# A gated feed-forward block beside top-k attention: its three GpSimd operations one to a tile, and its down projection two tiles later

## The chip, the cores and the metric

One NeuronCore of a Trainium2 chip runs the whole program. The metric is the device time of one execution in microseconds (us); the time before is the median of three runs. A core has TensorE (PE, matrix multiply; PEld is its weight load), VectorE (DVE), ScalarE (ACT), GpSimd (POOL) and SyncE (SP, which only issues transfers), each with its own queue of instructions, worked off in order. They meet at semaphores.

## The reference

Four transformer layers run one after the other over x of shape (4, 512, 256). The change is in the second half of the last layer. Cut to what matters there:

```python
# L3, for each of the 4 sequences (b), 16 heads of width 16
q = (h @ w_q + b_q).reshape(B, L, H, D)
kv = (ctx @ w_kv + b_kv).reshape(B, Lc, 2, H, D)
scores = einsum('bqhd,bkhd->bhqk', q, k) / sqrt(D)
top_s, top_i = top_k(scores, 16)
attn = softmax(top_s)
o = sum of attn * v at top_i;  x = x + gate * (o @ w_co + b_co)
# the gated feed-forward block
u = ln(x) @ w_m1 + b_m1
a, b = u[..., :1024], u[..., 1024:]
x = x + gate * (silu(a) * b @ w_m2 + b_m2)
```

## The kernel before

`top_layer` works on 4 phases (p, one for each sequence) of 64 tiles. A tile is one head's scores of 128 queries against 512 keys, 128x512 in fp32. The tiles are counted through as i, and c = i % 64 is the place in the phase. Every engine has its own loop over i, written out by hand, and at place c of it a `filler` puts in the other work: the projections for the next sequence (c up to 15), and for the sequence before, p - 1, the output projection (15 to 21) and the feed-forward block (22 to 62). In the last round of the loop, p = 4, there are no tiles left and only the feed-forward block of the fourth sequence runs.

A tile goes through the engines like this:

- TensorE, round i: `scores(i + 2)` into one of three banks S (L1740; it waits for `exponentials(i - 1)`), `transposes(i - 3)` of the finished weights pn into T (L1747; waits for `difference(i - 3)`), every fourth round `products` of four tiles with the values into O (L1752), every sixteenth round `tokens` (L1784, into A), then the filler.
- VectorE, `tile(i)`: the eight greatest of a row (L2444), the second removal of the tile before (L2431), the first removal (L2449), the scaled maximum nmax (L2450), the next eight (L2452); at some places `normalised` (L2459, L2463), then the filler.
- ScalarE, round i: `exponentials(i)` from S into probs (L991; waits for nmax and for `difference(i - 2)`), `turned(i - 3)` from T (L1003; waits for its transposes), the filler, `second_exponentials(i)` (L996; waits for the second removal of i, which VectorE does in tile i + 1), and every sixteenth round the copy of O (L1010).
- GpSimd, round i: `difference(i)` of the two exponentials into pn (L614; waits for `second_exponentials(i)`), then its filler.

The feed-forward block has 8 half steps j (NH = 8), each over three places. TensorE's `up(n, k)` (L1858) makes the gate half (n = 2j) at place 27 + 3j into bank T and the up half (n = 2j + 1) at 28 + 3j and 29 + 3j into bank A. ScalarE's `up_out` takes the gate half at place 27 + 3j with a tanh into `curve` (L1044) and a copy with bias into `gate_in` (L1045), and the up half at 29 + 3j into `ups` (L1040). `curve`, `gate_in` and `ups` have two buffers each, so the tanh of half step j waits until `hid` of half step j - 2 is there. GpSimd's `gated(j)` at 30 + 3j makes of them silu(a) * b, in three operations that each wait for the one before: an add (L629), a multiplication in place (L631), and the one that writes `hid` (L633). TensorE's `down` (L1869) takes all of `hid`, 4 row tiles t in 2 parts each, at places 52 to 59; its first instruction waits for all 8 `hid`. VectorE's `ffn_added` adds bias (L2510), multiplies by the gate (L2512) and adds to x (L2517), at places 55, 57, 59 and 61. GpSimd stores the finished sequence at place 62.

The waits of `up_out`, and where it comes in ScalarE's round:

```python
if j >= 2:
    act.wait_ge(hid_ready.handle, hid_ready.at(L, f, j - 1))
act.activation(curve[:, j % 2, :], X[0][:, :], ACT.Tanh, bias=hbias[:, j:j + 1], scale=0.5)
...
exponentials(i)
turned(i - LAG)
filler(p, c)
second_exponentials(i)
```

Of the kernel before, what the change touches and what calls it, by code (L numbers as in the profile page):

```python
# [26 lines left out]
ALU = mybir.AluOpType  # L27
# [107 lines left out]
def four_layers(nc, ins, out):  # L135
    ctx = ExitStack()
    with ctx:
# [295 lines left out]
        def up_at(n):  # L433

            return 27 + (2 * n + 1) * 3 // 4
# [66 lines left out]
        def _(pool):  # L502
# [103 lines left out]
            def top_layer(L):  # L606

                def difference(i):

                    if i >= 3:  # L610

                        pool.wait_ge(pT_psum.handle, pT_psum.before(L, i - 2))
                    pool.wait_ge(exp_ready.handle, exp_ready.before(L, i + 1))
                    pool.tensor_tensor(pn[:, i % 3, :], probs[:, i % 2, :], probs2[:, i % 2, :], ALU.subtract).then_inc(pn_ready.handle, 1)  # L614

                def context_values(b, pair):

                    bo = BCOLS[L]["qkv2"] + 2 * C
                    v = vzs[b % 2][:, 2 * pair:2 * pair + 2, :, 0:D]
                    pool.wait_ge(v_out.handle, v_out.before(L, 2 * b + pair + 1))  # L620
                    pool.tensor_tensor(v, v, BB[:, bo:bo + C].rearrange("p (o h d) -> p o h d", o=1, d=D).to_broadcast([P, 2, H, D]),
                                       ALU.add).then_inc(v_ready.handle, 1)

                def gated(f, j):

                    e = curve[:, j % 2, :]
                    pool.wait_ge(up_raw.handle, up_raw.at(L, f, j + 1))
                    pool.sem_inc(passed, 1)
                    step.did(pool.tensor_scalar(e, e, 1.0, None, ALU.add))  # L629
                    step.wait()  # L630
                    step.did(pool.tensor_tensor(e, e, gate_in[:, j % 2, :], ALU.mult))  # L631
                    step.wait()
                    pool.tensor_tensor(hid[:, j, :], ups[j % 2], e, ALU.mult).then_inc(hid_ready.handle, 1)  # L633

                for i in range(-TILES - 4, (B + 1) * TILES):
                    p, c = i // TILES, i % TILES
                    if c == 22 and p >= 1:
                        rstd_at(L, ffn_ln(p - 1))
                    if c == 60 and 0 <= p + 2 < B:
                        rstd_at(L, query_ln(p + 2))  # L640
                    if 0 <= p < B:
                        difference(i)
                    if c == 12 and 0 <= p + 1 < B:
                        context_values(p + 1, 0)
                    if c == 14 and 0 <= p + 1 < B:
                        context_values(p + 1, 1)
                    for j in range(NH):
                        if c == up_at(2 * j + 1) + 1 and p >= 1:
                            gated(p - 1, j)
                    if c == 62 and p >= 1:  # L650
                        b = p - 1
                        pool.wait_ge(x_done.handle, x_done.at(L, b, 1))
                        pool.dma_start(out[b * NT:(b + 1) * NT].rearrange("t p c -> p t c"),
                                       x_all[:, b * NT:(b + 1) * NT, :]).then_inc(stored, 16)
                    if c == TILES - 1:
                        step.reset()
# [461 lines left out]
        def _(pe):  # L1118
# [610 lines left out]
            def top_layer(L):  # L1729
# [132 lines left out]
                def down(f, t, part):  # L1862
                    if part == 0:
                        if t == 0:
                            pe.wait_ge(hid_ready.handle, hid_ready.at(L, f, NH))
                        if t >= 2:
                            pe.wait_ge(ffn_read.handle, ffn_read.at(L, f, t - 1))
                    for j in range(4 * part, 4 * part + 4):
                        x = mm(X[t % 2][:, 0:C], hid[:, j, t * P:(t + 1) * P], w(L, "w2", j), start=j == 0, stop=j == NH - 1)  # L1869
                    if part:  # L1870
                        x.then_inc(ffn_psum.handle, 1)

                def filler(p, c):
                    if 0 <= p + 1 < B:
                        if c == 0:
                            if p >= 2:
                                pe.wait_ge(ffn_read.handle, ffn_read.at(L, p - 2, NT))
                            elif p >= 0:
                                pe.wait_ge(v_out.handle, v_out.before(L, 2 * p + 2))
                            ln_turn(query_ln(p + 1))  # L1880
                        if 2 <= c < 6:
                            queries(p + 1, (c - 2) // 2, c % 2)
                        if 6 <= c < 10:
                            keys(p + 1, (c - 6) // 2, c % 2)
                        if 10 <= c < 14:
                            values(p + 1, c - 10)
                    if p >= 1:
                        if c == 15:
                            attended(p - 1)
                        if 17 <= c < 21:  # L1890
                            project_out(p - 1, c - 17)
                        if c == 25:
                            pe.wait_ge(out_read.handle, out_read.before(L, 2 * p))
                            ln_turn(ffn_ln(p - 1))
                        for h in range(4 * NH):
                            if c == 27 + h * 3 // 4:
                                up(p - 1, h // 2, h % 2)
                        if 52 <= c < 60:
                            down(p - 1, (c - 52) // 2, c % 2)

                pe.wait_ge(out_read.handle, out_read.before(3, 2 * B))
                pe.wait_ge(w_rest.handle, w_rest.before(3, 1))
# [109 lines left out]
        def _(dve):  # L2012
# [408 lines left out]
            def top_layer(L):  # L2421
# [98 lines left out]
                def filler(p, c):  # L2520
                    if p >= 1:
                        if c == 16:
                            attended(p - 1)
                        if c in (19, 21):
                            projected(p - 1, c // 2 - 9)
                        if c == 22:
                            stats(p - 1)
                        if c == 23:
                            applied(ffn_ln(p - 1), p - 1)
                        if c == 26:  # L2530
                            turned_out(ffn_ln(p - 1), p - 1, 2)
                        if c in (55, 57, 59, 61):
                            ffn_added(p - 1, (c - 55) // 2)
                    if 0 <= p + 1 < B and c == 1:
                        turned_out(query_ln(p + 1), p + 1, 1)
                    if 0 <= p + 2 < B:
                        if c == 60:
                            stats(p + 2)
                        if c == 61:
                            applied(query_ln(p + 2), p + 2)  # L2540
# [240 lines left out]
```

## Time and profile before

| what | value |
|---|---|
| median of 3 runs | 3715.59 us (3714.23 to 3717.11) |
| the profiled execution | 3713.26 us |
| its span, first to last instruction | 3711.5 us |
| mean granted TensorE clock | 0.914 |
| busy: TensorE, VectorE, ScalarE, GpSimd | 89%, 53%, 42%, 17% of the span |

The profile is of one execution. "Busy" is the time in which an engine's instructions run; a wait is idle time. The granted clock is the share of full speed that TensorE had. The top-k phases take about the last 930 us of the span: the tiles run to 3625, the fourth feed-forward block alone to the end.

### The profile page before, as it was taken

How to read it: one execution, taken by the hardware profiler on the slowest of the kernel's cores; microseconds unless marked ns; L12 is line 12 of the kernel's file. 1: busy time of each engine (PE TensorE's matmuls, PEld its weight loads, DVE VectorE, ACT ScalarE, POOL GpSimd, SP SyncE). 2: the span in 40 equal slices, each digit the busy share in tenths (PEclk: the TensorE clock that was granted, in tenths of full speed). 3: DMA queues.
4: the chain of work that ended last, by engine and by line, in shares of the span. 5: the costliest groups of instructions: out<-in, count | busy, mean ns of one | idle time of the engine just before them, and what ended most of it. 6: DMA issues, size and time to landing. Idle time of an engine off the chain costs nothing.

```text
span 3711.5 us, 44762 instructions
## 1 busy us (share of the span) xinstructions
PE 3290.1 (89%) x16744; PEld 1668.3 (45%) x16744; DVE 1963.2 (53%) x4360; ACT 1558.6 (42%) x2634; POOL 614.8 (17%) x548
## 2 busy tenths in 40 slices
PE   7999898998799999799999899877779999999996
PEld 3333344334455555434334433445555544544444
DVE  3556443563112222356655466313348997988972
ACT  1444434454222112144444444412326766665652
POOL 1000000000000000000000000001004446454464
PEclk8999999999799999899999999978879999988798
DMA  2000000000200000100000000020000000000000
GB/s 94 1 7 7 1 1 1 7 1 1 104 6 6 6 0 8 75 1 7 7 1 1 4 4 1 1 105 1 1 7 6 1 7 1 7 1 7 1 1 12
DMA packets 11431, 46.76 MB, mean 13 GB/s; under 512 B 1376, under 2 KB 5728, under 8 KB 9568
## 3 DMA queue, kind: packets, MB, share of 16 engines
q1 hardware_dynamic: 10656, 42.00, 3.0%
q8 instruction: 126, 2.06, 0.2%
q0 software_dynamic: 576, 2.10, 0.2%
q14 instruction: 73, 0.60, 0.1%
HBM read 42.00 MB, written 2.10 MB: 12 GB/s over the span
## 4 chain that ended last, share of the span: by engine, by line
PE 71%; DVE 10%; ACT 8%; POOL 5%; issue 4%; DMA 1%; another core or an unknown queue 0%; SPq 0%; DVEq 0%; POOLq 0%; ACTq 0%
PE S L1256 14%; PE O L1270 6%; PE A L1946 5%; PE S L1740 4%; ACT pT L753 3%; PE A L1233 3%; PE T L1956 3%; PE S L1233 2%; PE T L1747 2%; PE O L1752 2%; PE T L1367 2%; PE T L1311 2%; PE T L1357 2%; PE A L1357 1%; PE A L1367 1%
## 5 line engine op out<-in xcount | busy, mean ns | idle before, releaser
L753 ACT ACTIVATE pT<-S 128x512 f32<-128x512 f32 x1024 | 558.0, 596 | 922.5 <-PE S L1256 921.4
L2144 DVE TENSOR_REDUCE negmax<-S 128x1 f32<-128x512 f32 x512 | 353.4, 690 | 720.1 <-PE A L1233 569.7
L614 POOL TENSOR_TENSOR pn<-probs 128x512 f32<-128x512 f32 x256 | 324.5, 1271 | 400.6 <-ACT probs L996 391.6
L1256 PE MATMUL S<-W 32*128 32x512 f32 x1024 | 347.1, 659 | 48.9 <-ACT pT L753 47.4
L1256 PE MATMUL S<-stk 32*128 32x512 f32 x1024 | 345.4, 645 | 46.4 <-ACT pT L753 44.7
L2144 DVE TENSOR_REDUCE negmax<-A 128x1 f32<-128x512 f32 x512 | 348.4, 681 | 0.0
L1233 PE MATMUL S<-stk 32*128 32x512 f32 x512 | 305.8, 678 | 12.8 <-DVE negmax L2144 6.1
L1233 PE MATMUL A<-stk 32*128 32x512 f32 x512 | 305.9, 678 | 0.0
L1233 PE MATMUL S<-W 32*128 32x512 f32 x512 | 292.8, 652 | 5.3 <-issue 4.1
L1233 PE MATMUL A<-W 32*128 32x512 f32 x512 | 293.6, 653 | 0.0
L1003 ACT ACTIVATE pT<-T 128x512 f32<-128x512 f32 x256 | 152.9, 597 | 159.0 <-PE T L1747 156.6
L1747 PEld LDWEIGHTS T<-ident,pn 128*128 128x128 f32 x1024 | 118.6, 152 | 222.8 <-issue 159.4
L996 ACT ACTIVATE probs<-tmp,nmax 128x512 f32<-128x512 f32 x256 | 184.8, 722 | 71.9 <-DVE tmp L2431 71.1
L2444 DVE MAX8 top<-S 128x8 f32<-128x512 f32 x256 | 175.6, 686 | 61.6 <-PE S L1740 60.3
L545 POOL TENSOR_SCALAR rstd<-mv 128x4 f32<-128x4 f32 x37 | 8.4, 228 | 1190.6 <-DVE mv L2187 1046.7
L1256 PEld LDWEIGHTS S<-W 32*128 32x128 f32 x1024 | 112.1, 188 | 208.0 <-ACT pT L753 118.5
L1256 PEld LDWEIGHTS S<-stk 32*128 32x128 f32 x1024 | 112.3, 184 | 205.9 <-ACT pT L753 129.5
L991 ACT ACTIVATE probs<-S,nmax 128x512 f32<-128x512 f32 x256 | 176.3, 689 | 46.4 <-POOL pn L614 23.2
L1747 PE MATMUL T<-ident,pn 128*128 128x128 f32 x1024 | 185.4, 308 | 5.8 <-ACT pT L1003 5.8
L1740 PE MATMUL S<-stk,W 32*128 32x512 f32 x256 | 165.6, 730 | 24.1 <-ACT probs L991 23.4
L2452 DVE MAX8 top<-tmp 128x8 f32<-128x512 f32 x256 | 178.0, 695 | 0.0
L2449 DVE MATCH_REPLACE8 tmp<-top,S 128x512 f32<-128x512 f32 x256 | 174.1, 680 | 0.0
(390 smaller groups left out, 5874.5 us busy)
## 6 DMA issues: line engine op xcount, KB each, us to landing
W<-in_w SPq DMA_DIRECT2D x4, 2048.0 KB, 13.0
cx<-in_ctxT SPq DMA_DIRECT2D x12, 512.0 KB, 3.8
W<-in_w SPq DMA_DIRECT2D x1, 4358.0 KB, 14.4
W<-in_w SPq DMA_DIRECT2D x1, 3328.0 KB, 16.4
stk<-in_pw SPq DMA_DIRECT2D x2, 1536.0 KB, 6.7
W<-in_w SPq DMA_DIRECT2D x1, 3072.0 KB, 14.9
stk<-in_pw SPq DMA_DIRECT2D x1, 2304.0 KB, 9.2
x_all<-in_x SPq DMA_DIRECT2D x4, 512.0 KB, 14.2
```

The lines of the kernel that those rows point to most:

```text
L614: pool.tensor_tensor(pn[:, i % 3, :], probs[:, i % 2, :], probs2[:, i % 2, :], ALU.subtract).then_inc(pn_ready.handle, 1)
L753: act.activation(hT[:, i % 8, :], S[i % 2][:, :], ACT.Exp, scale=QSC).then_inc(exp_ready.handle, 1)
L991: act.activation(probs[:, i % 2, :], S[i % NS][:, :], ACT.Exp, bias=nmax[:, c:c + 1], scale=QSC).then_inc(s_free.handle, 1)
L996: act.activation(probs2[:, i % 2, :], rest[:, 1, i % 2, :], ACT.Exp, bias=nmax[:, c:c + 1], scale=QSC).then_inc(exp_ready.handle, 1)
L1233: mm(F[i % 2][:, :], q[rows(r), g, t * P:(t + 1) * P], k[rows(r), g, :], start=True, stop=True).then_inc(first_psum.handle, 1)
L1256: mm(S[i % 2][:, :], k[rows(r), g, t * P:(t + 1) * P], q[rows(r), g, :], start=True, stop=True).then_inc(second_psum.handle, 1)
L1270: x = mm(O[rows(r), :], vzs[p % 2][:, t, head(G * (gg % 4) + r), :], hT[:, (G * s + r) % 8, :], start=t == 0, stop=t == NT - 1)
L1740: mm(S[i % NS][:, :], q[rows(r), g, t * P:(t + 1) * P], k[rows(r), g // 2, :], start=True, stop=True).then_inc(scores_ready.handle, 1)
L1747: x = pe.transpose(T[0][:, k * P:(k + 1) * P], pn[:, j % 3, k * P:(k + 1) * P], ident[:, :])
L1946: x = mm(A[i % 2][:, :], W[:, o:o + P], comb[k], start=k == 0, stop=k == 3)
L2144: dve.tensor_reduce(negmax[:, gg % 2, t, row:row + 1], F[i % 2][:, :], AX.X, ALU.max, negate=True).then_inc(max_ready.handle, 1)
L2452: step.did(dve.max(tp[:, 8:16], r1))
```

## The change

The three operations of `gated` become three functions for three places: the add stays at 30 + 3j, the first multiplication goes to 31 + 3j (`curved`), the one that writes `hid` to 32 + 3j (`multiplied`). `down` goes from places 52 to 59 to places 54 to 61, `ffn_added` from 55, 57, 59, 61 to 57, 59, 61, 63, and GpSimd's store of the output from 62 to 63. Nothing else is changed.

```diff
@@ GpSimd
                     step.did(pool.tensor_scalar(e, e, 1.0, None, ALU.add))
+                def curved(f, j):
+                    e = curve[:, j % 2, :]
                     step.wait()
                     step.did(pool.tensor_tensor(e, e, gate_in[:, j % 2, :], ALU.mult))
+                def multiplied(f, j):
                     step.wait()
-                    pool.tensor_tensor(hid[:, j, :], ups[j % 2], e, ALU.mult).then_inc(hid_ready.handle, 1)
+                    pool.tensor_tensor(hid[:, j, :], ups[j % 2], curve[:, j % 2, :], ALU.mult).then_inc(hid_ready.handle, 1)
...
                     for j in range(NH):
-                        if c == up_at(2 * j + 1) + 1 and p >= 1:
+                        if p >= 1 and c == up_at(2 * j + 1) + 1:
                             gated(p - 1, j)
-                    if c == 62 and p >= 1:
+                        if p >= 1 and c == up_at(2 * j + 1) + 2:
+                            curved(p - 1, j)
+                        if p >= 1 and c == up_at(2 * j + 1) + 3:
+                            multiplied(p - 1, j)
+                    if c == 63 and p >= 1:
@@ TensorE
-                        if 52 <= c < 60:
-                            down(p - 1, (c - 52) // 2, c % 2)
+                        if 54 <= c < 62:
+                            down(p - 1, (c - 54) // 2, (c - 54) % 2)
@@ VectorE
-                        if c in (55, 57, 59, 61):
-                            ffn_added(p - 1, (c - 55) // 2)
+                        if c in (57, 59, 61, 63):
+                            ffn_added(p - 1, (c - 57) // 2)
```

## Rows read from the trace of the kernel before

**Rows 1.** The page: busy time and share of each engine over the span.

```profile
PE 3290.1 (89%) x16744; PEld 1668.3 (45%) x16744; DVE 1963.2 (53%) x4360; ACT 1558.6 (42%) x2634; POOL 614.8 (17%) x548
```

**Rows 2.** Stretches of the top-k stage: us, engine busy (instructions), clock, DMA share, GB/s.

```profile
3049.00:3134.00 85.00, 80.96 (x430) 34.98 (x429) 77.28 (x202) 62.56 (x105) 60.07 (x48) 1.00 0.00 1
3134.00:3152.00 18.00, 15.05 (x61) 9.04 (x62) 6.63 (x17) 6.52 (x11) 9.41 (x8) 0.53 0.00 1
...
3356.00:3367.00 11.00, 8.50 (x47) 5.20 (x47) 3.41 (x8) 4.74 (x8) 7.69 (x6) 0.53 0.01 1
...
3574.00:3592.00 18.00, 14.54 (x60) 8.87 (x60) 6.83 (x17) 6.53 (x11) 9.92 (x8) 0.53 0.00 0
```

**Rows 3.** Timeline, second block's up stretch: start, length, instruction, idle time before.

```profile
3329.67 1.27 POOL L614 TENSOR_TENSOR pn<-probs 128x512 f32<-128x512 f32 x1 [1.95 <-ACT probs L996]
...
3335.05 2.51 POOL L614 TENSOR_TENSOR pn<-probs 128x512 f32<-128x512 f32 x2
...
3336.42 0.69 ACT L991 ACTIVATE probs<-S,nmax 128x512 f32<-128x512 f32 x1 [1.16 <-POOL pn L614]
...
3337.49 0.69 ACT L1044 ACTIVATE W<-T,hbias 128x512 f32<-128x512 f32 x1
...
3338.62 0.74 ACT L996 ACTIVATE probs<-tmp,nmax 128x512 f32<-128x512 f32 x1
...
3339.50 1.27 POOL L614 TENSOR_TENSOR pn<-probs 128x512 f32<-128x512 f32 x1 [1.94 <-ACT probs L996]
```

**Rows 4.** Timeline, start of the first block's down projection.

```profile
3132.40 0.68 DVE L2444 MAX8 top<-S 128x8 f32<-128x512 f32 x1
...
3133.18 2.49 POOL L614 TENSOR_TENSOR pn<-probs 128x512 f32<-128x512 f32 x2
...
3134.54 0.69 ACT L991 ACTIVATE probs<-S,nmax 128x512 f32<-128x512 f32 x1 [2.34 <-DVE nmax L2450]
...
3135.28 2.07 PE L1740 MATMUL S<-stk,W 32*128 32x512 f32 x2 [2.78 <-ACT probs L991]
...
3137.39 0.70 DVE L2444 MAX8 top<-S 128x8 f32<-128x512 f32 x1 [2.25 <-PE S L1740]
...
3140.62 1.26 POOL L633 TENSOR_TENSOR hid<-BB,W 128x512 f32<-128x512 f32 x1
...
3141.93 3.78 PE L1869 MATMUL T<-W,hid 128*128 128x256 f32 x8 [1.67 <-POOL hid L633]
...
3147.75 0.70 DVE L2444 MAX8 top<-S 128x8 f32<-128x512 f32 x1 [7.62 <-PE S L1740]
...
3154.05 0.26 DVE L2459 RECIPROCAL rden<-A 128x16 f32<-128x16 f32 x1 [3.55 <-PE A L1784]
```

**Rows 5.** Instructions of L614 and L629: ns least/median/greatest, first and last start.

```profile
L614 POOL TENSOR_TENSOR pn<-probs x256: 1256/1269/1402, 2786.2 to 3626.3; 128x512 f32<-128x512 f32 x128
...
L629 POOL TENSOR_SCALAR W<-W x32: 1479/1488/1506, 3070.0 to 3685.1; 128x512 f32<-128x512 f32 x32
```

**Rows 6.** Waits from 2870 on: who waited for whom, us in total, times, longest.

```profile
ACT W L1044 <- POOL hid L633: 11.0, 5, 2.3
```

**Rows 7.** Timeline, TensorE and the up copy in the second block's up stretch.

```profile
3321.19 1.12 PE L1740 MATMUL S<-stk 32*128 32x512 f32 x2
...
3323.69 1.12 PE L1740 MATMUL S<-stk 32*128 32x512 f32 x2
...
3323.80 0.69 ACT L1040 ACTIVATE BB<-A,SV 128x512 f32<-128x512 f32 x1 [0.26 <-PE A L1858]
...
3325.23 1.88 PE L1858 MATMUL T<-xnT,W 128*128 128x512 f32 x4
...
3331.80 1.08 PE L1752 MATMUL O<-pT,vz 128*32 128x128 f32 x32
```

**Rows 8.** Instructions of L2512, the gate multiplication of `ffn_added`.

```profile
L2512 DVE TENSOR_TENSOR res<-res,gates x16: 424/755/1376, 3155.1 to 3706.4; 128x256 f32<-128x256 f32 x16
```

## The prediction

> **What bounds the kernel now.** I read the page first, for the shares and the end [rows 1]: TensorE is busy 89% of the span, no other engine over 53%. Only the top-k stage at the end holds the changed code, and there the share says little, so I cut that stage into stretches. The reader is to see two kinds of stretch [rows 2]. While a block's up projections run (3049 to 3134) TensorE is busy 80.96 of 85 us at full clock and VectorE 77.28: nobody has much to spare. Where the down projection starts, three times (3134, 3356, 3574), VectorE is busy only 6.63 of 18, 3.41 of 11 and 6.83 of 18 us, and the granted clock is 0.53. So some 11.4, 7.6 and 11.2 us of VectorE time are lost at those three places, and the question is who holds it up. The fourth block has no tiles beside it; each engine's order of instructions there is the same after the change, so it is priced at nothing.
>
> The timeline of the up stretch shows its rhythm. One half step of the feed-forward block takes three tiles, and it repeats in 9.83 us: `difference` (L614) starts at 3329.67 and again at the same place at 3339.50 [rows 3]. Followed round: after that `difference` GpSimd runs the three operations of `gated`, and only at 3335.05 the two `difference`s that had become due; ScalarE's `exponentials` waits 1.16 us for the first of them (3336.42), then come tanh (3337.49), gate input, `second_exponentials` (3338.62) and the next `difference` 0.88 us later. This ring, not an engine's load, sets 3.28 us a tile. VectorE's own need is about 2.65 a tile (from the start of the tile at 3132.40 to its free state at 3137.39 less 2.25 is 2.74, less a small overlap) [rows 4].
>
> At the start of the down projection [rows 4] the same thing hurts more: `exponentials` of tile 51 starts at 3134.54, behind a `difference` that followed three operations; scores of tile 54 wait 2.78 us for it; then the down projection waits 1.67 us for the last `hid` (started 3140.62), at half clock. VectorE waits 2.25 us, then 7.62, then 3.55 us behind tokens that stand behind the second half of the first down step.
>
> **The change part by part.**
>
> *The spread, in the up stretch.* Nothing is removed: per step one add of 1.49 us and two multiplications that cost what a `difference` does, 1.27 us [rows 5]; a `difference` with all three behind it takes 5.38 us, from 3329.67 to 3335.05 [rows 3]. GpSimd's load stays about 7.9 us per three tiles, against 9.8 now. What goes: two `difference`s no longer stand behind three operations, so the ring above opens. What comes: `hid` j is finished in tile 32+3j, and tanh j+2, which writes over its buffer, is due in the very next tile, 33+3j; before, two tiles lay between. Now those waits occur just five times, 11.0 us in all, and in the last block [rows 6]. I go round the new ring with the measured pieces: copy of the up half, to `second_exponentials` 0.57; to its `difference` 0.88; that 1.25; `hid` 1.27; handover 0.08; tanh 0.56 and gate input 0.57 to the next `second_exponentials`; 0.61 to `exponentials` and 0.70 for it; handover 0.06; then TensorE from a score to the next up copy, 3321.19 to 3323.80, 2.61 [rows 3, 7]. Sum 9.16 us; where a batch of `products` falls into that last iteration, 1.1 more (its matmuls last 1.08) [rows 7]. TensorE alone needs 2.50 (3321.19 to 3323.69) twice and 3.42 (3323.69 to 3325.23 plus 1.88) once, 8.42, and 1.2 more where `products` fall into the cycle. Over four cycles, in which three batches fall, one of them into the ring: 9.16, 9.6, 9.6, 10.3, sum 38.7 against 4 x 9.83 = 39.3. Six cycles of a block can feel it, and the first of them run on slack that VectorE has in its buffers. I take a gain of 0.3 us a block. Bounds: 0.98 us x 6 x 3 = 18 us gained if TensorE alone set the pace with one batch in two cycles (8.42 + 0.4 = 8.85 against 9.83); at the other end 10.3 in each of six cycles, 0.5 x 6 x 3 = 9 us lost.
>
> The row shows 1,488 ns for the add, which has one tensor input, and 1,269 ns for the operation with two [rows 5]. The Trainium skill (GPSIMD Engine Reference, 4.1 Engine selection) says the reverse, that one input runs at about line rate and two inputs at half of VectorE's speed; its 3.1 gives about 1.03 cycles an element for the simple loop, an estimate of 0.44 us here. By that the chain of the next part would end some 2 us earlier. The row decides, and the sum uses it.
>
> *The spread and the later down projection, at its start.* I write out block 0; GpSimd starts add 6 about 4.15 us ahead of 3133.18, at 3129.04. From there it has, without a pause, add 6, difference 49, mult 6, 50, hid 6, 51, add 7, 52, mult 7, 53, hid 7: two at 1.5 and nine at 1.27, with handovers 14.7 us, so `hid` 7 ends at 3143.75, not at 3141.9. It is later because two more `difference`s are now ahead of it. But difference 49 ends at 3131.85 instead of 3134.4, so `exponentials` 51 starts near 3132.1 and scores 54 near 3132.85: the 2.78 us wait goes. TensorE then does scores 55 and 56, transposes and the tokens, held a little by 51 and 52, and is through by 3139.75. The down projection waits from there to 3143.75: 4.0 us. Idle in all 4.4 us, against 2.78 + 1.67 = 4.45. For TensorE two waits become one.
>
> What is gained is VectorE's: two more tiles of scores are ready before that wait. It goes on from 3132.40 through tile 56, five tiles and one `normalised` (0.7), to 3143.7. Tile 57 needs scores that follow the first down step. With the clock halved by the wait, as it was in all three blocks (0.53) [rows 2], this step takes 3.7 (3.78 before) and the score 2.1: 3149.6, 5.9 us idle. Behind it stand the first addition (1.4 us for the second down part) and the scores behind `products` and the third down step, 3.0 us. Sum 10.3 against 2.25 + 7.62 + 3.55 = 13.4: 3.1 us a block. The shorter slow stretch of block 1 has both numbers smaller, 7.2 against 10.4, with the same difference. From tile 57 to 63 VectorE is the bound before and after.
>
> Bounds: if the clock doesn't fall, the step takes 1.9 and a score 1.1, tile 57 idles 3.1 us, and only small waits follow: about 9.3 us a block gained. If the slow stretch goes on through all eight down tiles, an iteration takes twice 3.4 where VectorE needs 3.6 with its additions, so each further 10 us at half clock takes 5 us from TensorE: up to 2 to 5 us a block lost.
>
> *The additions*, `ffn_added` at 57, 59, 61, 63: the same four on VectorE, two tiles on, the last behind tile 63. The multiplication in them takes 0.42 to 1.38 us [rows 8], by whether a `difference` runs beside it, so up to 0.95 either way for each; as many meet before as after, and I price them at nothing. The cover is that VectorE is the bound there in both orders. Next in line: at tile 0 of the next phase TensorE waits for `ffn_read` of two phases before (once, f = 0); VectorE's first operation of it ends half a microsecond into the next tile, TensorE gets there 1.5 us into it. *The store* of the output moves from 62 to 63: GpSimd's queue then has `difference` 63 ahead of it, which ends 3.4 us after VectorE's tile, and `x_done` comes after 1.9. No wait; the issue takes its microsecond one tile later. Its DMA is not on SP's queue, where nothing moves.
>
> Sum: (3.1 + 0.3) x 3 = 10.2 us. The profiled execution is 3713.26 us (span 3711.5 and 1.8 around it), so 3703 by it; the median of the runs is 2.3 above it, 3715.6 - 10.2 = 3705.4.
>
> **Rivals.**
> 1. *The clock doesn't fall* at the single wait, or this is short, because GpSimd gets ahead in the opened ring. For it: it has slack of 2 us per three tiles. Against: a wait of 1.67 to 2.8 us went with a halved clock each time. (9.3 + 0.3) x 3 = 29 us: 3687.
> 2. *Nothing measurable.* TensorE's idle time is the same 4.4 us, and what VectorE gains ahead of the wait it gives back behind it, as the eight down steps follow just as closely. For it: the idle sums. 3712 to 3718.
> 3. *The new ring decides: slower.* tanh waits for `hid` of the tile before. It decides from 9.83 us a cycle on; at 10.3 in every cycle it costs 9 us, less a remainder of 2 from the other part: 3722. For it: the tight place, one tile instead of three. Against: the sum of 9.16.
> 4. *The clock stays low* through the down tiles, since the wait is in one piece: 5 us more in two blocks, 3716 to 3721.
> 5. *The opened ring gives more*, because the chain of waits went through it: with the 9.3 us of the other part and its full 18 us 3688, with half of it 3697. Against: the new ring's 9.16.
>
> **How the numbers follow.** Forecast case (3697 to 3711, rival 5's half included) 0.48, of which 0.35 lies over the bound of 0.2%, 7.4 us, about what a measurement here can tell from no change; rival 1 0.14; rival 2 0.20; rivals 3 and 4 together 0.18, of which 0.15 over the bound and 0.03 within. Faster 0.35 + 0.14 = 0.49, the same 0.13 + 0.20 + 0.03 = 0.36, slower 0.15. The range 3687 to 3720 leaves out the worse part of 3 and the best of 1 and 5 together. The likeliest case's own range is 3697 to 3711.
>
> **What would show it.** Right: in the first three blocks no wait of about 2.8 us of scores for `exponentials`; one wait of the down projection for `hid` of about 4 us, and its clock at half behind it; VectorE idle about 10 us between tiles 54 and 60; tanh waiting for `hid` in the up stretch, at a rhythm of 9.1 to 10.3 us in place of a constant 9.83. Wrong: a wait for `hid` under 1.5 us (then the gain is larger), a rhythm over 9.83 on average, or a slow stretch longer than 20 us (then none).

## The result and the profile after

The changed kernel takes 3689.6 us (median of 4 runs, 3686.50 to 3691.46); the kernel before on the same chip takes 3714.91 (4 runs, 3711.01 to 3717.11). The ratio is 0.9929, 95% interval 0.9916 to 0.9941: 25 us less, where 10.2 were forecast. The profiled execution took 3689.09 us (span 3687.2, mean clock 0.920), 24.2 less than the one of before (3713.26, clock 0.914).

The page of the changed kernel, busy time of each engine, answers to [rows 1]:

```profile
PE 3273.0 (89%) x16744; PEld 1660.5 (45%) x16744; DVE 1956.7 (53%) x4360; ACT 1555.5 (42%) x2634; POOL 613.2 (17%) x548
```

The counts are the same and the shares too; so again the stretches have to tell it. Stretches of the changed kernel; the columns are those of [rows 2]:

```profile
3049.00:3134.00 85.00, 81.01 (x433) 35.23 (x430) 76.47 (x200) 63.23 (x108) 59.01 (x47) 1.00 0.00 1
3134.00:3152.00 18.00, 14.17 (x77) 8.47 (x78) 13.52 (x37) 9.41 (x16) 12.21 (x11) 0.81 0.01 1
```

The window of the up stretch looks much as it was; cut by tiles, below, it is not. In the 18 us at the start of the down projection VectorE is busy 13.52 us and not 6.63, and the clock is 0.81 and not 0.53.

The timeline of that start (first block) answers to [rows 4]:

```profile
3134.05 1.12 PE L1751 MATMUL S<-stk,W 32*128 32x512 f32 x2 [0.33 <-ACT probs L1002]
...
3138.74 1.12 PE L1751 MATMUL S<-stk,W 32*128 32x512 f32 x2 [0.34 <-ACT probs L1002]
...
3140.29 0.60 PE L1795 MATMUL A<-ident,x_all 128*128 128x128 f32 x4
...
3143.01 1.26 POOL L640 TENSOR_TENSOR hid<-BB,W 128x512 f32<-128x512 f32 x1
...
3144.33 3.78 PE L1880 MATMUL T<-W,hid 128*128 128x256 f32 x8 [3.44 <-POOL hid L640]
3148.04 1.27 PE L1751 MATMUL S<-stk,W 32*128 32x512 f32 x2
...
3152.46 0.42 DVE L2523 TENSOR_TENSOR res<-res,gates 128x256 f32<-128x256 f32 x1
```

The 2.78 us wait of the scores is now 0.33; the down projection waits once, 3.44 us. Its first step lasts 3.78 us at the half clock, as before, but the score behind it already 1.27 and not 2.07: here the clock is at half only from 3141.6 to 3148.4, 6.8 us, and 3.4 us each in the other two blocks (before, 17, 10 and 17 us).

To see where the time went I cut the three phases that hold a feed-forward block at the ends of VectorE's tiles 26, 50 and 63, in each kernel. In the table "51 to 63" runs from the end of tile 50 to the end of tile 63; all are sums over three phases, in us of the profiled executions.

| stretch | before | after | difference |
|---|---|---|---|
| tiles 51 to 63 (down) | 176.6 | 146.9 | -29.7 |
| tiles 27 to 50 (up) | 220.3 | 219.9 | -0.4 |
| tiles 0 to 26 | 259.8 | 263.6 | +3.8 |
| after the last tile | 87.0 | 88.8 | +1.8 |

With +0.2 ahead of the phases this is the -24.3 of the spans. The -0.4 of the up stretch hides two things. These are its first phase before and after, both at full clock, and the second phase of before, with 8 us of half clock in it:

```profile
3053.53:3125.30 71.77, 69.84 (x388) 30.10 (x388) 65.74 (x172) 52.80 (x90) 51.70 (x41) 1.00 0.00 1
```

```profile
3053.78:3126.57 72.79, 69.64 (x388) 30.11 (x388) 65.90 (x171) 53.34 (x91) 51.65 (x41) 1.00 0.00 1
```

```profile
3269.95:3346.83 76.88, 75.11 (x394) 32.31 (x394) 66.66 (x171) 52.73 (x90) 51.83 (x41) 0.95 0.00 1
```

In the first and third phase, where the clock is the same, the changed kernel is 1.0 and 1.2 us slower (71.77 and 71.64 us before, 72.79 twice after). Only the second phase is shorter (74.27), and there the kernel before had the half clock. The rows of "51 to 63", the second phase of before and then of after:

```profile
3346.83:3402.62 55.79, 49.16 (x259) 27.88 (x258) 43.37 (x106) 29.80 (x50) 26.78 (x22) 0.89 0.00 1
```

```profile
3335.47:3383.32 47.85, 43.58 (x249) 25.40 (x248) 39.36 (x103) 26.72 (x45) 25.25 (x21) 0.96 0.00 1
```

Over the three, VectorE's idle time went from 43.7 to 24.9 us (-18.8) and its busy time from 132.9 to 122.1 (-10.8). The second part is the one that the prediction had at nothing. Two things make it up. The fourth addition (L2521, L2523, L2526) now stands behind the cut but for its first instruction: 4.6 us, most of what the other rows of the table lose. And the first three meet GpSimd's `difference` less: 6.2 us. The instructions of the gate multiplication after, against [rows 8] with its median of 755 ns, and one that collided in the kernel before, with the `difference` beside it:

```profile
L2523 DVE TENSOR_TENSOR res<-res,gates x16: 424/424/868, 3152.5 to 3682.2; 128x256 f32<-128x256 f32 x16
```

```profile
3154.96 1.26 POOL L614 TENSOR_TENSOR pn<-probs 128x512 f32<-128x512 f32 x1 [3.55 <-ACT probs L996]
3155.13 1.38 DVE L2512 TENSOR_TENSOR res<-res,gates 128x256 f32<-128x256 f32 x1
```

GpSimd's operation keeps its 1.26 us, VectorE's goes from 0.42 to 1.38. The Trainium skill (GPSIMD Engine Reference, 8. Key points) says that GpSimd shares its SBUF interfaces with VectorE, with contention for VectorE's instructions that have two SBUF inputs; the row agrees.

The ring of the up stretch, timeline of the second block after, answers to [rows 3, 7]:

```profile
3301.99 0.69 ACT L1051 ACTIVATE BB<-A,SV 128x512 f32<-128x512 f32 x1 [0.70 <-PE A L1869]
...
3304.66 1.27 POOL L640 TENSOR_TENSOR hid<-BB,W 128x512 f32<-128x512 f32 x1
3306.02 0.69 ACT L1055 ACTIVATE W<-T,hbias 128x512 f32<-128x512 f32 x1 [1.67 <-POOL hid L640]
...
3311.55 0.69 ACT L1051 ACTIVATE BB<-A,SV 128x512 f32<-128x512 f32 x1 [0.26 <-PE A L1869]
```

The waits of the same kernel (who for whom, us, times, longest), against [rows 6]:

```profile
DVE top L2455 <- PE S L1751: 38.2, 32, 4.4
...
ACT W L1055 <- POOL hid L640: 45.4, 23, 2.3
```

tanh waits 23 times for `hid`, 45.4 us in all; 18 of these waits are new, the other five stand in the fourth block as before. The up copies of a block follow each other at 9.67, 9.14, 10.71, 9.56, 10.55, 9.14 and 9.78 us. In the kernel before they did not follow at a constant 9.83 but, in the second block, at 9.67, 8.63, 10.77, 9.78, 10.17, 8.63 and 9.83. The eight copies of the second block, before and after:

```profile
L1040 ACT ACTIVATE BB<-A,SV x8: 687/687/687, 3285.0 to 3352.4; 128x512 f32<-128x512 f32 x8
```

```profile
L1051 ACT ACTIVATE BB<-A,SV x8: 687/687/688, 3272.5 to 3341.0; 128x512 f32<-128x512 f32 x8
```

From the first to the last it is 67.5 us before and 68.5 after, and the same 1.0 to 1.1 us more in the other two blocks. VectorE's waits for scores were 53.0 us in the kernel before.

### The profile page after: what moved, and what is told of

Read it like the earlier page. It is cut to its first block, busy times and chain, and to the rows that moved or that the text cites. A ratio compares the mean times of both kernels' runs of the same rounds, so it can differ in the third digit from the quotient of the medians.

```text
span 3687.2 us, 44763 instructions
## 1 busy us (share of the span) xinstructions
PE 3273.0 (89%) x16744; PEld 1660.5 (45%) x16744; DVE 1956.7 (53%) x4360; ACT 1555.5 (42%) x2634; POOL 613.2 (17%) x548
## 2 busy tenths in 40 slices
DMA packets 11431, 46.76 MB, mean 13 GB/s; under 512 B 1376, under 2 KB 5728, under 8 KB 9568
## 4 chain that ended last, share of the span: by engine, by line
PE 74%; DVE 9%; ACT 8%; issue 4%; POOL 4%; DMA 1%; another core or an unknown queue 1%; SPq 0%; DVEq 0%; POOLq 0%; ACTq 0%
PE S L1267 14%; PE O L1281 6%; PE A L1957 5%; PE S L1751 4%; ACT pT L764 3%; PE A L1244 3%; PE T L1967 3%; PE T L1758 2%; PE S L1244 2%; PE O L1763 2%; PE T L1378 2%; PE T L1322 2%; PE T L1368 2%; PE A L1368 2%; PE A L1378 1%
## 5 line engine op out<-in xcount | busy, mean ns | idle before, releaser
L614 POOL TENSOR_TENSOR pn<-probs 128x512 f32<-128x512 f32 x256 | 325.6, 1272 | 383.2 <-ACT probs L1007 371.4
```

## The experiments

Two theories at first. Theory A (the prediction's): the two additional tiles of scores ahead of the wait are the gain, about 3 us a block, and the clock after it takes the rest. Theory B (rival 1): the wait is the same, but the slow stretch behind it is short, which is worth 9 us a block. When the table showed VectorE's busy time too, a third came in, C: the additions' new places. In each edit "-" is the changed kernel, unless it says otherwise. Times are medians of 4 to 10 runs, beside 13 to 19 runs of the kernel before on the same chip: e1 to e4 beside 3713.28 us, e5 to e8 beside 3714.80, e9 to e11 beside 3715.24, e12 beside 3715.51. The ratio with its 95% interval is to those.

### Parts alone, and other distances

**e1_later_only**: the three operations together again, everything else as changed.

```diff
-                        if p >= 1 and c == up_at(2 * j + 1) + 2:
+                        if p >= 1 and c == up_at(2 * j + 1) + 1:
                             curved(p - 1, j)
-                        if p >= 1 and c == up_at(2 * j + 1) + 3:
+                        if p >= 1 and c == up_at(2 * j + 1) + 1:
                             multiplied(p - 1, j)
```

> The down projection, the additions and the store stay two places later, but the three operations of a half step stand together at place 30 + 3j again. Both parts count (my theory after the result): hid 7 is ready as early as before, so the down projection's own wait vanishes, but exponentials 51 still stands behind three operations, the wait of 2.8 us stays and the clock falls there. Per block 4 to 6 us less than the kernel before: 3697 to 3703 us. Rival, the later place is everything: 3686 to 3691. Rival, the spread is everything: 3712 to 3718.

Measured: 3708.89 us (3701.09 to 3712.62), ratio 0.9984 [0.9975, 0.9994]. The scores' wait is there again (2.78, 2.78 and 3.08 us), the down projection waits for nothing. "51 to 63" is 151.7 us: 24.9 of the 29.7 come without the spread. But of the whole time only 4.4 us do (3713.28 - 3708.89).

**e2_spread_one_later** and **e3_spread_three_later**: spread, but the down projection from tile 53 or 55.

```diff
-                        if 54 <= c < 62:
-                            down(p - 1, (c - 54) // 2, (c - 54) % 2)
+                        if 53 <= c < 61:                                   # e3: 55 <= c < 63
+                            down(p - 1, (c - 53) // 2, (c - 53) % 2)
-                        if c in (57, 59, 61, 63):
+                        if c in (56, 58, 60, 62):                          # e3: 58, 60, 62, 63
```

> The operations stay spread, the down projection is only one place later than before (53 to 60), the additions at 56, 58, 60 and 62. If VectorE's loss is the wait less what was prepared ahead of it, one tile less is ready: the wait of the down projection grows by one iteration of TensorE, from 3.4 to about 5.5 us, VectorE idles 2.6 us more a block: 3697 us. Rival, the place of the down projection doesn't matter once the operations are spread: 3687 to 3692.

> The operations stay spread, the down projection is three places later than before (55 to 62), the additions at 58, 60, 62 and 63. The wait shrinks by one iteration of TensorE, from 3.4 to about 1.3 us, VectorE's wait at tile 58 to 1.8 us, the clock may stay at full: 2.5 to 4 us less a block than the changed kernel, 3678 to 3682 us. Rival, what is gained at the start is given back at the end, where two additions now stand at 62 and 63 in a row and run into the next phase: 3686 to 3692.

Measured: e2 3712.24 us (3704.78 to 3719.76), 0.9994 [0.9979, 1.0008]; e3 3685.14 (3684.55 to 3690.69), 0.9923 [0.9906, 0.9939]. "51 to 63" is 160.2 and 141.9 us (after: 146.9). In e2 VectorE is idle 8.7, 8.6 and 8.5 us ahead of tile 56, for tokens that stand behind the first down step, against 4.4 ahead of tile 57 in the changed kernel. The spread without the second tile of distance takes 16.4 us off the stretch and nothing that can be told off the median; a third tile takes 5.0 us more off the stretch, and the profiled execution gives more than that back in "27 to 50" (225.1 us) and behind the last tile (93.1 us, 88.8 after).

**e4_two_places**: both multiplications in the tile after the add. **e10_two_places_again** is the same kernel on another chip.

```diff
-                        if p >= 1 and c == up_at(2 * j + 1) + 3:
+                        if p >= 1 and c == up_at(2 * j + 1) + 2:
                             multiplied(p - 1, j)
```

> The add stays at 30 + 3j, both multiplications at 31 + 3j, so hid is ready one tile before the tanh that waits for it; the rest as in the changed kernel. If the tight ring of tanh on hid costs the up stretch 1.0 us a block and hid 7 one tile sooner shortens the wait by 1.3 to 2 us: 3 us less a block than the changed kernel, 3680 us. Rival, two operations together bring back the wait of exponentials for difference, 0.5 us a cycle: 3690 to 3697.

> The kernel with add at 30 + 3j and both multiplications at 31 + 3j once more, beside the changed kernel on one chip. By the earlier median it is 11 us under the changed kernel, 3678 us. By the stretches, 7 us come from the up projections (212.8 against 219.9) and 2.8 from tiles 51 to 63. Rival, the earlier difference was the clock's luck in other stretches: within 3 us of the changed kernel.

Measured: e4 3678.61 us (3665.05 to 3681.32), 0.9908 [0.9891, 0.9924]; e10 3682.99 (3668.09 to 3695.41), 0.9919 [0.9898, 0.9941]. The up copies follow at 9.67, 8.47, 10.6, 9.56, 9.67, 8.47 and 9.67 us: the shorter cycles lie below the new ring's 9.14, and "27 to 50" is 212.8 us against 219.9. The last `hid` is early: nothing waits for it in two of the blocks, and the down projection waits 0.61 us for it in the second. Timeline of e4 at the first down step:

```profile
3132.67 1.26 POOL L640 TENSOR_TENSOR hid<-BB,W 128x512 f32<-128x512 f32 x1
...
3133.99 3.10 PEld L1880 LDWEIGHTS T<-W,hid 128*128 128x128 f32 x8
...
3134.19 3.44 PE L1880 MATMUL T<-W,hid 128*128 128x256 f32 x8
```

No wait for `hid` in this block, only waits of scores of 0.88 and 0.45 us, and yet the clock is at half for 6.8 us. "51 to 63" is 144.1, 2.8 less than after. So the gain in the down stretch doesn't hang on this wait; e4's further gain is the up stretch's.

**e7_two_places_three_later**: e4 with e3's places.

> Add at 30 + 3j, both multiplications at 31 + 3j, and the down projection three places later than before (55 to 62), additions at 58, 60, 62 and 63. If what counts is only that the last hid comes two or more tiles ahead of the down projection, nothing more is left to gain at its start against the kernel with two places and place 54, and the end gives back 1 to 2 us a block as it did with three places: 3679 to 3684 us. Rival, the gain goes on with each place: 3670 to 3675 us.

Measured: 3696.69 us (3676.36 to 3702.38), 0.9932 [0.9905, 0.9959]. "51 to 63" is 146.2; the two gains don't add.

### The clock alone

Matmuls whose result nobody reads, of the size of an up step's, stand ahead of the waiting down projection, so that TensorE works while it waits. The output stays what it was.

```diff
+                def kept_busy(f, n):
+                    pe.wait_ge(sil_ready.handle, sil_ready.at(L, f, NH))
+                    for m in range(n):
+                        mm(X[0][:, :], w(L, "w1", 0, 0, P, 2 * HID), xnT[:, 0, :], start=True, stop=True)
...
+                        if c == 54:                    # e6, in the kernel before: 3 at 51, 2 at 52
+                            kept_busy(p - 1, 3)        # e8, in e4: 1 at 52, 1 at 53
```

> The changed kernel, and three matmuls of 128x512 whose result nothing reads (0.94 us each) at place 54, ahead of the wait of the down projection, so that TensorE works through 2.8 of the 3.4 us; the output is the same. If the half clock behind the wait costs what the rows say, the first down step falls from 3.8 to 1.9 us and VectorE's wait at tile 57 from 4.4 to 2.2 to 2.6: 6 us less in three blocks, stretch of tiles 51 to 63 near 46 to 49 us, 3683 us. Rival, the clock is not what VectorE waits for, only hid is: no change in that stretch (51.0, 47.9, 48.1).

> The kernel before, with the same unread matmuls at its two waits: three at place 51 (2.8 us) and two at place 52 (1.9 us). Nothing of the change is in it. If the long stretches at half clock (17, 10 and 17 us) are the larger part of the difference between my sum and the measured time, they go, and the stretch of tiles 51 to 63 falls from 61.8, 55.8 and 59.0 us by 5 to 7, 2 to 4 and 5 to 7 us: 3697 to 3702 us in all. Rival, the waits themselves are the loss and the clock only follows: no change, 3711 to 3717 us.

> The kernel with two places (add, then both multiplications; down projection from 54) and one unread matmul of 0.94 us at each of the places 52 and 53, where TensorE waits 0.9 and 0.5 us for exponentials. If these short waits make the clock fall there, it stays up, the first down step takes 1.9 in place of 3.4 us, and VectorE's idle 3.1 to 3.6 us at tiles 56 and 57 halves: 1.5 us less a block, 3674 us. Rival, the matmuls only add 0.4 us of work where TensorE is the bound: 3679 to 3682 us.

Measured: e5 3694.93 us (3690.26 to 3697.73), 0.9941 [0.9924, 0.9957]; e6 3717.71 (3714.25 to 3732.91), 1.0017 [1.0001, 1.0032]; e8 3680.05 (3679.71 to 3681.51), 0.9904 [0.9887, 0.992]. "51 to 63", first phase of before, e6 (the kernel before, kept busy), and e5 (the changed one, kept busy):

```profile
3125.30:3187.12 61.82, 52.36 (x258) 29.57 (x258) 46.23 (x118) 29.92 (x50) 28.03 (x24) 0.82 0.00 1
```

```profile
3126.99:3184.20 57.21, 50.56 (x268) 27.75 (x268) 46.22 (x117) 29.85 (x50) 28.06 (x24) 0.94 0.00 1
```

```profile
3128.86:3177.98 49.12, 47.31 (x265) 26.48 (x264) 43.36 (x115) 28.63 (x49) 27.36 (x24) 1.00 0.00 1
```

This measures the two parts of the idle time apart. The first down step runs at full clock in all three blocks of both (1.94 to 1.99 us). So VectorE is idle 33.1 us in e6 and 19.5 in e5, over three phases: the order alone brings 13.6 us, 4.5 a block (forecast 3.1). The clock's loss was 10.6 us before (43.7 - 33.1) and is 5.4 after (24.9 - 19.5): 5.2 us more. With the 10.8 of busy time the sum is 29.6 of the 29.7. Both theories have a part, and neither is more than half of it. The order's part is shown; the clock's 5.2 us rest on one execution of each kernel, and e9, below, takes them in doubt. The whole time of e5 and e6 did not follow their stretch: e6 gained 10.5 us in it and gave back 5.7 in "27 to 50" and 4.0 behind the last tile, and its median is 2.9 us longer, the interval just over 1. e8 took 5.6 us off e4's stretch (138.5 against 144.1), and its median is no shorter (3680.05, e4 3678.61 on another chip). So keeping TensorE busy at one place is no gain here.

### The additions alone

**e9_additions_only**: the kernel before, with `ffn_added` at 57, 59, 61, 63 and the store at 63. **e11_changed_again**: the changed kernel beside it on the same chip.

```diff
-                        if c in (55, 57, 59, 61):
-                            ffn_added(p - 1, (c - 55) // 2)
+                        if c in (57, 59, 61, 63):
+                            ffn_added(p - 1, (c - 57) // 2)
```

> The kernel before with only the additions at 57, 59, 61 and 63 and the store at 63; operations together, down projection from 52. If the additions gain by meeting fewer of GpSimd's operations because ScalarE and GpSimd run later behind VectorE where TensorE is the bound, then their place alone gives nothing, and the third down step, which waits for the first addition, now comes first: it waits, and the stretch of tiles 51 to 63 grows; 3715 to 3725 us. Rival, the place alone saves the 1.2 to 2.3 us a block that VectorE's busy time fell by: 3708 to 3711 us.

> The changed kernel once more, on the chip of the two others: 3687 to 3692 us, the stretch of tiles 51 to 63 near 147 us in three blocks, as in its first profile. If the slow stretches in it are a matter of the single execution, this sum differs by more than 5 us.

Measured: e9 3707.49 us (3692.04 to 3723.73), 0.9976 [0.996, 0.9992]; e11 3692.53 (3689.48 to 3698.78), 0.9947 [0.9932, 0.9963]. I expected no gain from the additions alone and a longer stretch; "51 to 63" fell from 176.6 to 160.4. But most of these 16.2 us are no gain of the edit. First phase of e9, "51 to 63", and its gate multiplications:

```profile
3121.66:3176.80 55.14, 47.65 (x259) 26.83 (x258) 43.56 (x116) 29.38 (x50) 27.92 (x24) 0.92 0.00 1
```

```profile
L2512 DVE TENSOR_TENSOR res<-res,gates x16: 424/426/1407, 3152.1 to 3685.1; 128x256 f32<-128x256 f32 x16
```

VectorE's busy time over the three phases is 122.5 us, as in the changed kernel (132.9 before): theory C's part stands without the spread and without the later down projection. As in the changed kernel, 4.6 us of them are only moved behind the cut, where two of the fourth additions meet a `difference` (1,407 and 1,397 ns); some 6 are gained. The other 5.8 are idle time, and none of it stands where the edit acts. The scores' waits for `exponentials` are as before, but ahead of tile 55 and of the tokens behind it VectorE is idle 4.9 and 1.6 us in the first phase and not 7.6 and 3.6, and 6.3 and 1.6 in the third and not 7.6 and 3.5: 7.8 us less, with the clock at half for 6.8 and 10.2 us there and not 17 and 17. The second phase is within 0.1 us at both places. Each time this lies ahead of the place where the block's first addition stood (3146.4 us in the first phase; its new place is 3151.71). In the first phase it can only be a difference between two executions of one order, and in the third nothing points to more. Behind that place VectorE waits 0.7 us more in each phase, ahead of tile 59. The two waits of the first phase, and the first instruction at its new place:

```profile
3141.39 0.70 DVE L2444 MAX8 top<-S 128x8 f32<-128x512 f32 x1 [4.88 <-PE S L1740]
...
3145.78 0.26 DVE L2459 RECIPROCAL rden<-A 128x16 f32<-128x16 f32 x1 [1.64 <-PE A L1784]
...
3151.71 0.40 DVE L2510 TENSOR_TENSOR res<-T,BB 128x256 f32<-128x256 f32 x1
```

The changed kernel's second profile, e11, has 149.3 us in "51 to 63" (146.9 in the first) and 229.8 in "27 to 50" (219.9), where its first and third phase hold half clock; the second, at full clock, is 72.8. In its first block the clock is at half for 10.2 us behind the wait of 3.45 us, and not for 6.8:

```profile
3134.00:3152.00 18.00, 14.00 (x71) 8.02 (x72) 12.71 (x35) 8.41 (x16) 11.67 (x10) 0.75 0.00 1
```

**e12_additions_earlier**: the changed kernel with the additions one tile earlier.

```diff
-                        if c in (57, 59, 61, 63):
-                            ffn_added(p - 1, (c - 57) // 2)
+                        if c in (56, 58, 60, 62):
+                            ffn_added(p - 1, (56, 58, 60, 62).index(c))
```

> The changed kernel with the additions one place earlier, at 56, 58, 60 and 62, all else as in it. The first addition then stands ahead of tile 57, for whose scores VectorE has to wait anyway, and behind the end of the second down part, which comes 1 us later than those scores: VectorE stands at the first addition while tile 57 is ready. If the additions' place is worth what the kernel with them alone showed, the stretch of tiles 51 to 63 grows from 147 to 155 to 160 us in three blocks, and the whole goes to 3694 to 3700 us. Rival, their place counts only where GpSimd's operations meet them: 147 to 150 us, 3689 to 3693 us.

Measured: 3710.08 us (3694.93 to 3724.95), 0.9985 [0.9965, 1.0005]. "51 to 63" is 159.9 us, busy 128.2 of it (after: 146.9 and 122.1). Of these 13.0 us 4.6 are only the fourth addition, which stands ahead of the cut again. One place of the additions costs the other 8.3 us, 6.8 of them idle time and 1.5 busy (6.0 in all against e11), and most of the gain in the median. Waits of e12, then its second phase, then its gate multiplications:

```profile
DVE res L2521 <- PE T L1880: 67.9, 5, 45.5
...
DVE top L2455 <- PE S L1751: 21.1, 26, 1.5
```

```profile
3335.57:3388.90 53.33, 49.46 (x259) 28.25 (x258) 41.44 (x105) 29.65 (x49) 26.19 (x22) 0.90 0.00 1
```

```profile
L2523 DVE TENSOR_TENSOR res<-res,gates x16: 424/698/716, 3150.2 to 3690.8; 128x256 f32<-128x256 f32 x16
```

Here the first addition stands ahead of tile 57, and it needs both halves of the first down step. VectorE stands 6.5, 7.6 and 6.2 us there (after: 4.4, 4.2, 4.4, for the score) and then meets a `difference` again (median 698 ns).

### The whole time and the clock

The stretches account for the down stretch, but the medians don't add up from the parts: against the kernel before on the same chip -7.8 us for the additions alone (e9), -4.4 for additions and distance (e1), -22.7 with the spread (e11). The top-k stage from 2950 us to the end, with the clock in the column after POOL's, for the kernel before:

```profile
2950.00:3711.50 761.50, 687.80 (x3592) 348.96 (x3590) 609.40 (x1564) 443.54 (x733) 394.87 (x315) 0.87 0.01 4
```

for the changed kernel:

```profile
2950.00:3687.20 737.20, 670.09 (x3592) 340.75 (x3590) 603.17 (x1564) 440.31 (x733) 393.07 (x315) 0.90 0.01 5
```

for e1 and for e4:

```profile
2950.00:3701.80 751.80, 689.70 (x3601) 349.77 (x3600) 606.67 (x1568) 441.49 (x734) 395.15 (x316) 0.87 0.01 4
```

```profile
2950.00:3663.30 713.30, 658.59 (x3558) 335.86 (x3556) 594.96 (x1547) 435.61 (x725) 390.12 (x313) 0.91 0.01 5
```

Added up, the clock is at half for 200 us of this stage in the kernel before, 148 in the changed one, 193 in e1, 156 in e9, 200 in e2 and 135 in e4, and these executions took 3713.3, 3689.1, 3703.7, 3692.0, 3714.2 and 3665.1 us: the same order. The others keep to it less well: e3 166 us for 3690.7, e6 179 for 3714.3, e7 193 for 3696.8. Most of the changed kernel's half-clock time lies in tiles 0 to 26, far from the change, but it is as long there as before (109 and 108 us). Of the 52 us that went, 39 went from "51 to 63" and 8 from "27 to 50".

It also differs between executions of one kernel, and these fall into groups. The ten of e9 took 3692 to 3695 us four times (mean clock of the execution 0.919 to 0.920), 3707 to 3709 five times (0.915) and 3724 once (0.911). e12: 3695 to 3698 three times (0.920), the others 3708 to 3725 (0.912 to 0.917). e10: 3668 and 3670 (0.922), the others 3681 to 3695 (0.916 to 0.918). The profiled executions of e4, e9, e10 and e12 are of the shorter groups. The ten of the changed kernel (with e11) lie between 3686 and 3699, of the kernel before's 64 beside the experiments ten lie between 3701 and 3708 and most of the others between 3710 and 3721. So a median tells also how often a kernel falls into which group; that the shorter time and the higher clock go together is shown, which of them makes the other, at places far from the change, isn't.

## Why the prediction was right, and where it wasn't

The direction and the range held; the size was 10.2 us for 25.

*The spread in the up stretch.* This step failed. The ring of 9.16 us was measured as 9.14, twice a block, and tanh waits as forecast. But the other three of four cycles, forecast at 9.6, 9.6 and 10.3, take 10.71, 9.56 and 10.55: four cycles are 39.96 us and not 38.7. The yardstick was nearly right, as four cycles of the kernel before make 39.35, though it was read from one cycle and is no constant rhythm. So the average of four cycles went from 9.84 to 9.99 us (of all seven in a block, from 9.64 to 9.79), where over 9.83 was named as a sign of being wrong, and at full clock the stretch lost 1.0 to 1.2 us a block where 0.3 were to be gained. The -0.4 us over three blocks comes from the half clock in one block of the kernel before. e4 shows the ring from the other side: with `hid` a tile earlier the same stretch is 70.45 us in two of its blocks, against 72.8 in the changed kernel and 71.7 in the kernel before. Why two of the cycles take 10.6 is not shown. (In the bound of 18 us, 8.42 + 0.4 makes 8.82 and not 8.85; nothing rests on it.)

*Two waits become one.* Right: 3.44 us for 4.0, `hid` 7 done at 3144.27 for 3143.75, TensorE through at 3140.89 for 3139.75, which is what made the wait shorter. VectorE ahead of tile 57 was idle 4.4 us for 5.9, and 1.2 us behind it for 4.4. With the first down step at full clock (e5 and e6) the order's gain is 4.5 us a block for 3.1.

*The clock behind the wait.* This step failed: "With the clock halved by the wait, as it was in all three blocks (0.53)", and from it the two numbers behind the first step, score 2.1 and then 3.0 us. The clock did fall, and the first step took the 3.78 us, but it came back after 6.8, 3.4 and 3.4 us, where it had taken 17, 10 and 17. The score lasted 1.27. The 5.2 us that this is worth between the profiles can't be put down to the order: e9, in the order of before up to that place, had 6.8, 10.2 and 10.2 us, and its waits there are 7.7 us shorter than in the profile of before; the changed kernel's second profile had 10.2 us in its first block. In most of these blocks the low stretch is shorter behind the new order; how much the order has to do with it stays open. Rival 1 had this in its words "or this is short", and its 3687 is nearest to the result. That is in part luck: of its 9.3 us a block 6.3 came as idle time (18.8 over three blocks), and the remainder was made up by the additions, which it had at nothing too.

*The additions.* This step failed most: "as many meet before as after, and I price them at nothing". Fewer meet: the median of the gate multiplication fell from 755 to 424 ns, and VectorE's busy time in the stretch by 10.8 us, of which 4.6 only moved behind tile 63. The cover named, that VectorE is the bound there in both orders, was itself the reason to price them: a bound engine's extra 6 us are paid in full. e12 adds a second price that the sum didn't have, the distance from the down step to the addition that reads it: one tile less costs 8.3 us in three blocks, most of it idle time.

Added up, the runs show 13.6 us for the order, 6.2 for the additions and some -3 for the up stretch: about 17 of the 24 us between the two profiled executions. The rest goes with half-clock stretches of these two executions: the 5.2 us above, and some 3.6 in the second phase of the up stretch.

*The store* and *the order on the queues*: nothing was seen of them, as forecast. *Rivals 2 to 5* did not occur: no wait cancelled the gain, the ring did not cost the whole, the slow stretch was not longer, and the ring did not open. Rival 3 had the mechanism of the up stretch, though: the new ring makes it slower, by some 3 us in place of its 9.

Open: why slow stretches elsewhere lie where they do, and why the executions of one kernel fall into groups some 14 us apart. The medians of e7 and e9 and the whole-time effect of e5 and e6 can therefore not be read back from one stretch, and of the changed kernel's 25 us some part is of this kind. Nor is it shown why the spread, which takes 4.8 us off the down stretch (e1 against the changed kernel) and adds 3 to the up stretch, is worth 18 us in the medians beside the kernel before (-4.4 and -22.7).

## What to carry to other kernels

When an order is moved by hand, price what each moved group meets at its new place: which engine runs beside it, and how far behind its producer it then stands. An operation on the engine that bounds the stretch was not free here: some 6 us for four short groups a block. And compare a stretch of two kernels only where the granted clock is the same: the up stretch's -0.4 us was a loss of 1.0 to 1.2 a block and one slow piece. The best version found is e4, both multiplications in one tile, additions and down projection as changed: 3682.99 us on the chip where the changed kernel took 3692.53 and the one before 3715.24.

## What the runs showed of the hardware

The half clock is no fixed price of a wait. Behind the down projection's waits of 2.57 to 3.46 us it lasted 3.4 to 10.2 us (changed kernel and e11), behind waits of 2.78 to 3.08 and 1.67 us close together 6.8 to 17 us (kernel before and e9), and in e4 it lasted 6.8 us in each block behind waits of at most 1.09 us. With unread matmuls in front of it a wait of 2.04 us (e6) and one of 0.98 (e8) were passed at full clock. The whole stretch kept to 1.00 in the three blocks of e8 and in the first of e5 (0.96 in the others), and the whole kernel was not faster for it. A VectorE multiplication of two SBUF inputs (128x256) takes 424 ns alone and up to 1,376 in the kernel before beside a `difference`, while GpSimd's own 1,269 grow to 1,402 at most.
